# Gate row carried with each token through the expert stage

## The edit

Rows of `xs_rows`, `h_tok`, `xt` and `blank` grow from 129 to 257 numbers: token, gate row, number. ScalarE copies the gate rows into `h2_tok` ahead of the token copy, once per group. VectorE multiplies by the gate from `xt` where it copied PSUM to `yo`; since `xt` is now read until then, the load of tile k waits for `yo` of tile k-4 in place of its transpose. The multiply of the last stage goes. `c_sb` and `c_silu` move into `act_c`.

```diff
+ROW = 2 * D + 1
-        h2_t, h2_tok = sb("h2_t", [P, GT]), sb("h2_tok", [P, TG, D + 1])
+        h2_t, h2_tok = sb("h2_t", [P, GT]), sb("h2_tok", [P, TG, ROW])
...
-        xt = ring[:, 4 * P:4 * P + U * (D + 1)].rearrange("p (r d) -> p r d", r=U)
+        xt = ring[:, 4 * P:4 * P + U * ROW].rearrange("p (r d) -> p r d", r=U)
...
-        xs_rows = nc.dram_tensor("xs_rows", (SPARE + NE * P, D + 1), F32, kind="Internal").ap()
+        xs_rows = nc.dram_tensor("xs_rows", (SPARE + NE * P, ROW), F32, kind="Internal").ap()
...
             def load_tile(k):
                 row = sp.value_load(row_tab[0:1, k:k + 1], min_val=0, max_val=SPARE + (NE - 1) * P)
-                positive(sp, s["xt_read"], k - U + 1)
+                positive(sp, s["yo"], k - U + 1)
                 positive(sp, s["numbered"], k - U + 1)
                 sp.dma_start(xt[:, k % U, :], xs_rows[bass.ds(row, P), :]).then_inc(s[f"xt_in{k % U}"], 16)
...
             def c_h2tok(j):
                 filled(act, "c", C_FREED, C_BACK, j)
                 positive(act, s["scattered"], 16 * TG * j)
+                f(h2_tok[:, :, D:2 * D].rearrange("p (b t) d -> p b t d", b=GB),
+                  gate_b[:, GB * j:GB * (j + 1), :].unsqueeze(2).broadcast_to([P, GB, TG // GB, D]), ACT.Copy)
                 f(h2_tok[:, :, 0:D], CW[1][:, :].rearrange("p (t d) -> p t d", t=TG), ACT.Copy).then_inc(s["c_h2tok"], 1)
...
             def e_out(k):
                 dve.wait_ge(s["down_ps"], k + 1)
                 positive(dve, s[f"ys_out{k % 2}"], 16 * (k // 2))
-                dve.tensor_copy(yo[:, k % 2, :], bank[2][:, 0:D]).then_inc(s["yo"], 1)
+                tt(yo[:, k % 2, :], bank[2][:, 0:D], xt[:, k % U, D:2 * D], ALU.mult).then_inc(s["yo"], 1)
...
             for j in range(G):
-                rows = y_rows[:, j * TG:(j + 1) * TG, :]
                 dve.wait_ge(s[f"gathered{j}"], 16)
-                g4 = gate_b[:, GB * j:GB * (j + 1), :].unsqueeze(2).broadcast_to([P, GB, TG // GB, D])
-                tt(rows.rearrange("p (b t) d -> p b t d", b=GB), rows.rearrange("p (b t) d -> p b t d", b=GB), g4, ALU.mult)\
-                    .then_inc(s["weighted"], 1)
-                dve.wait_ge(s["weighted"], j + 1)
-                tt(x_all[:, j * TG:(j + 1) * TG, :], x_all[:, j * TG:(j + 1) * TG, :], rows, ALU.add).then_inc(s["final_sum"], 1)
+                tt(x_all[:, j * TG:(j + 1) * TG, :], x_all[:, j * TG:(j + 1) * TG, :], y_rows[:, j * TG:(j + 1) * TG, :], ALU.add)\
+                    .then_inc(s["final_sum"], 1)
```

More of the change, by code:

```diff
@@ L87, in build @@
             "gelu_done", "prod_done", "down_ps", *(f"w12_in{r}" for r in range(4)), "yo", "numbered", "row_idx", "ys_out0", "ys_out1",
-            *(f"gathered{j}" for j in range(G)), "weighted", "final_sum", "out_done",
+            *(f"gathered{j}" for j in range(G)), "final_sum", "out_done",
         )
@@ L112, in build @@
         eps_ln, eps_rms, one = sb("eps_ln", [P, 1]), sb("eps_rms", [P, 1]), sb("one", [P, 1])
-        c_sb, c_silu, c_t = sb("c_sb", [B, D]), sb("c_silu_sb", [B, D]), sb("c_t", [P, B])
+        c_t = sb("c_t", [P, B])
         gate16 = sb("gate16", [B, D])
@@ L159, in build @@
         act_c = sb("act_c", [P, 2, GT])
+        c_sb, c_silu = act_c[0:B, 0, 0:D], act_c[0:B, 0, D:2 * D]
         gate_t1, gate_t2, gate_t3 = (hid[0:B, k * D:(k + 1) * D] for k in range(3))
@@ L184, in build @@
         number, row_idx = sb("number", [P, TILES]), sb("row_idx", [P, 2], U32)
-        blank = hc[:, :, :, :].rearrange("p r h t -> p (r h t)")[:, 0:NE * (D + 1)].rearrange("p (e d) -> p e d", e=NE)
+        blank = hc[:, :, :, :].rearrange("p r h t -> p (r h t)")[:, 0:NE * ROW].rearrange("p (e d) -> p e d", e=NE)
         ring = hs[:, :, :, :].rearrange("p r h t -> p (r h t)")
@@ L435, in _ @@
             setup(pool.tensor_scalar(token[:, :], iota_k[:, :], pid[:, :], None, ALU.add))
-            setup(pool.tensor_copy(blank[:, :, D], token[:, NT + NE:NUMBERS]))
+            setup(pool.tensor_copy(blank[:, :, ROW - 1], token[:, NT + NE:NUMBERS]))
             setup(pool.tensor_scalar(region[:, :], iota_j[:, 0:NE], float(REG), None, ALU.mult))
@@ L477, in _ @@
             pool.wait_ge(s["pool_setup"], POOL_SETUP + 1)
-            pool.tensor_copy(blank[:, :, D], token[:, NT:NT + NE]).then_inc(s["pool_setup"], 1)
+            pool.tensor_copy(blank[:, :, ROW - 1], token[:, NT:NT + NE]).then_inc(s["pool_setup"], 1)
             pool.wait_ge(s["pool_setup"], POOL_SETUP + 2)
@@ L1070, in e_ext @@
                 f(ext[:, k % 2, :], bank[0][:, 0:P], ACT.Copy).then_inc(s["ext"], 1)
-                f(number[:, k:k + 1], xt[:, k % U, D:D + 1], ACT.Copy).then_inc(s["numbered"], 1)
+                f(number[:, k:k + 1], xt[:, k % U, ROW - 1:ROW], ACT.Copy).then_inc(s["numbered"], 1)
             def e_gelu(k):
@@ L1261, in c_slots @@
                 positive(dve, s["scattered"], 16 * TG * j)
-                dve.tensor_copy(h2_tok[:, :, D:D + 1].rearrange("p t o -> p (t o)"), token[:, bass.ds(j * TG, TG)])
+                dve.tensor_copy(h2_tok[:, :, ROW - 1:ROW].rearrange("p t o -> p (t o)"), token[:, bass.ds(j * TG, TG)])
                 dve.tensor_copy(slot[:, :], slot_f[:, :]).then_inc(s["c_slot"], 1)
```

## What the kernel has to compute

```python
# x: 16 x 256 tokens of 128 numbers (float32); gb: one gate row of 128 numbers per batch entry
x = x + ga * mamba_and_dense_ffn(layernorm(x) * (1 + ca) + sa)      # attention-like half
h = layernorm(x) * (1 + cb) + sb
xf = h.reshape(-1, 128)
shared = gelu(xf @ w1s) * (xf @ w2s) @ w3s
idx = argmax(xf @ Wg, axis=-1)                                      # one of 8 experts
final = 0
for e in range(8):
    y = gelu(xf @ W1[e]) * (xf @ W2[e]) @ W3[e]
    final = final + where(idx == e, y, 0)
out = x + gb * (shared + final)
```

## Where the time went without the edit

| what | value |
|---|---|
| median time | 853.6 us |
| time of the profiled execution, its span | 855.75 us, 854.0 us |
| busy: PE, DVE, ACT, POOL | 81%, 79%, 58%, 47% |
| expert loop: first and last transpose | 719.21 us, 826.26 us |
| step between two transposes where TensorE waits for nothing | 2.79 us |
| loads of token rows | 39, 64.5 KB each |
| DMA share and rate, 719 to 835 us | 0.67, 203 GB/s |
| last stage: gather issues begin, first and last VectorE operation begin | 837.18 us, 840.05 us, 850.59 us |

### Profiler output for the unedited kernel

How to read it: one execution, slowest core, us unless ns; L and a number is a source line. 1 busy time by engine, 2 the same in 40 slices (tenths; PEclk the granted TensorE clock), 3 DMA queues, 4 the chain that set the end, 5 groups by cost and what they waited for, 6 DMA issues and landing times.

```text
span 854.0 us, 9938 instructions
## 1 busy us (share of the span) xinstructions
PE 695.0 (81%) x2798; PEld 390.6 (46%) x2798; DVE 671.4 (79%) x774; ACT 498.1 (58%) x988; POOL 400.6 (47%) x273
## 2 busy tenths in 40 slices
PE   4737669879987998898799879878978663999990
PEld 2413224435443443444344344434333233999990
DVE  4389999999999999899989999998994542333335
ACT  4587657777677767678765777764442331333320
POOL 2035554566456545645664474556545022344331
PEclk9759979999999999999999999999999976999995
DMA  7344544345343533534454455335452204777757
GB/s 207 69 125 112 138 121 118 92 114 149 97 123 110 137 98 115 135 103 122 108 139 99 126 116 131 95 112 141 122 151 85 74 15 147 230 224 218 219 187 203
DMA packets 78709, 111.66 MB, mean 131 GB/s; under 512 B 8064, under 2 KB 31824, under 8 KB 78656
## 3 DMA queue, kind: packets, MB, share of 16 engines
q1 hardware_dynamic: 76128, 105.82, 45.9%
q0 software_dynamic: 2528, 5.20, 1.7%
HBM read 100.82 MB, written 10.18 MB: 130 GB/s over the span
## 4 chain that ended last, share of the span: by engine, by line
PE 32%; DVE 26%; ACT 16%; SPq 10%; issue 8%; POOL 4%; DMA 3%; DVEq 0%; POOLq 0%; ACTq 0%
DVE hs L1297 11%; PE bank L674 9%; PE bank L595 8%; DVE bx L1288 7%; ACT da L987 6%; SPq L367 4%; PE bank L660 3%; POOL hc L449 3%; PE bank L554 2%; SPq L378 2%; SPq L364 2%; PE bank L584 2%; SPq L381 2%; PE bank L668 1%; ACT tmp_c L846 1%
## 5 line engine op out<-in xcount | busy, mean ns | idle before, releaser
L449 POOL TENSOR_TENSOR hc<-hs,bcs 128x1024 f32<-128x1024 f32 x128 | 301.4, 2355 | 284.1 <-DVE bx L1288 265.5
L1297 DVE TENSOR_TENSOR_SCAN hs<-da,bx 128x1024 f32<-128x1024 f32 x128 | 292.3, 2284 | 3.2
L674 PE MATMUL bank<-hc,ident 128*128 128x512 f32 x512 | 249.3, 616 | 44.4 <-POOL hc L449 44.4
L674 PEld LDWEIGHTS bank<-hc,ident 128*128 128x128 f32 x512 | 94.8, 193 | 175.6 <-issue 103.8
L987 ACT ACTIVATE da<-dt,neg_a 128x510 f32<-128x510 f32 x256 | 163.1, 708 | 10.4 <-DVE dt L1193 6.2
L1288 DVE TENSOR_TENSOR bx<-keep,bcs 128x1024 f32<-128x1024 f32 x128 | 157.9, 1233 | 5.8 <-DVE hs L1297 0.5
L1407 DVE TENSOR_TENSOR da<-da,bank 128x512 f32<-128x512 f32 x39 | 26.8, 687 | 78.5 <-PE bank L763 78.5
L943 ACT ACTIVATE act_c<-bank 128x512 f32<-128x512 f32 x64 | 38.1, 596 | 80.2 <-PE bank L595 80.1
L763 PE MATMUL bank<-hs,a_or_experts 128*128 128x128 f32 x624 | 77.5, 278 | 0.0
L763 PEld LDWEIGHTS bank<-hs,a_or_experts 128*128 128x128 f32 x624 | 74.3, 195 | 0.0
L459 POOL DMA_INDIRECT xs_rows<-h_tok,slot x32 | 39.3, 1227 | 68.5 <-DVE slot L1263 42.0
(11 more groups left out here) (205 smaller groups left out, 912.8 us busy)
## 6 DMA issues: line engine op xcount, KB each, us to landing
bcs<-bc_rows SPq DMA_DIRECT2D x128, 512.0 KB, 4.8
a_or_experts<-in_L_ffn_W SPq DMA_DIRECT2D x86, 256.0 KB, 3.0
hs<-xs_rows SPq DMA_DIRECT2D x39, 64.5 KB
x_all<-in_L_attn_hidden_states SPq DMA_DIRECT2D x8, 256.0 KB, 5.0
keep<-ys_rows SPq DMA_DIRECT2D x8, 256.0 KB, 5.2
out<-x_all SPq DMA_DIRECT2D x8, 256.0 KB, 3.5
sh_rows<-sh_stage SPq DMA_DIRECT2D x7, 256.0 KB, 5.2
keep<-sh_rows SPq DMA_DIRECT2D x7, 256.0 KB, 4.0
```

Of the source, the lines that this page charges most:

```text
L449: pool.tensor_tensor(hc[:, n % RING_P], hs[:, n % RING_H], bcs[:, n % RING_C, 1].unsqueeze(1).broadcast_to([P, H, GT]), ALU.mult)\
L674: last = mm(Y[h][:, :], ident[:, :], hc[:, n % RING_P, h, :], start=False, stop=(n == NS - 1))
L1297: dve.tensor_tensor_scan(hs[:, n % RING_H].rearrange("p h t -> p (h t)"), da[:, n % RING_A].rearrange("p h b t -> p (h b t)"), bx[:, :], 0 ...
```

## Timing with the edit

Slower: a run takes 2.3% more time than it did.

The changed kernel takes 876.22 us (median of six runs, 869.13 to 884.47) against 853.69 us before, 22.5 us more. The ratio, with a 95% interval, is 1.0231 (1.0202 to 1.026), which is 19.7 us (17 to 22); it leaves out the one slow run (884.47 us) and is not the quotient of the two medians.

The account below looks back on a forecast made before the run. The prediction took the expert loop, in TensorE steps of 2.79 us, and the last stage of overlapping gathers, VectorE operations and stores to end the time: 853.6 + 14.5 - 1.5 + 0.5 = 867 us, range 858 to 878.

Parts of the forecast that it names:

- The step that carried the forecast: Expert loop: the load of tile k starts only when tile k-4 has left PSUM, 2.3 us are left, +14.5 us.
- One size inside that step: Expert loop: a row load of 128.5 KB in place of 64.5 KB was taken to need 3.2 us.
- The forecast step of 3.27 us: Expert loop: two steps take 2.79 + 0.49 + 0.05 + 3.2 = 6.53 us, so 3.27 us a step.
- nearly every transpose: Expert loop: with loads of 3.2 us and 2.3 us left, TensorE waits at nearly every transpose.
- The step that failed: ScalarE's gate copies, wider scatters and zero rows fall mostly into idle time: +0.5 us together.
- The last stage: Last stage: eight multiplies of 0.61 us leave VectorE, 4.9 us, of which only 1.5 us reaches the end.
- Wider scatters and zero rows: Wider scatters and zero rows fall mostly into idle time, inside the +0.5 us that also covers ScalarE's gate copies.

## Review

### Why the prediction was right in direction and low in size

- The step that carried the forecast held. It said that a load of token rows which may start only when the tile four back has left PSUM has 2.3 us left, needs more, and costs the loop 14.5 us. The loop grew from 107.0 to 122.2 us. The main cause of the slower kernel is this later start of the row loads: with the one wait changed in the kernel before, and nothing else, it took 868.27 us against 854.16 us (+14.1), and with six ring places in place of four the changed kernel fell from 876.22 to 861.72 us (-14.5; 12.5 by the ratios to before, 1.0231 and 1.0084).
- One size inside that step had the wrong reason: that 128.5 KB in place of 64.5 KB would lengthen the load to 3.2 us. The kernel with the changed wait alone, at 64.5 KB, lost as much (loop 121.9 us), and its median landing was 2.3 us against 2.4 us with the wider rows. That 3.2 us still served has luck in it: what made loads long were single late landings at either size, up to 4.3 us from issue at 64.5 KB and up to 4.7 us at 128.5 KB. The forecast step of 3.27 us came out at 122.2 / 38 = 3.22 us. The bytes are not without effect: where the loop ran at the pace of before, the loads landed in 2.5 us at 64.5 KB (gate copy alone added) and in 3.0 us at 128.5 KB (six places), which cost nothing there, as they were issued earlier. The Trainium skill, "DMA: Bandwidth & Descriptors", section "Latency and other measured facts", gives a DMA a fixed cost of about 2 us and puts most of it into the round trip that confirms the data in the target memory. The near equal 2.3 and 2.4 us at half and full size agree, while 2.5 and 3.0 us show a part that grew; no run here splits a load into parts.
- TensorE did not wait at nearly every transpose, as the prediction said, but at 21 of 38, for 0.8 us on average (17.4 us in all, the first tile's wait left out), often with one or more free steps between two stalls.
- The step that failed is the one that put ScalarE's gate copies into idle time, with 0.5 us for them, the wider scatters and the zero rows together. With the copies alone added, the kernel before took 860.54 us against 853.37 us: +7.2 us (ratio 1.0088, 1.0055 to 1.0121). Each copy lasts 0.62 us and ScalarE is 57% busy, but the copy stands ahead of the group's first gelu in ScalarE's order. VectorE multiplies that gelu's output ahead of its next scan, and waited 5.1 us in place of 2.7 us for it in seven groups. VectorE was busy 487 of the 510 us from 130 to 640 us in the kernel before, so its waits there are mostly lost time. In the profiles the scans took 602.1 to 602.5 us from first to last in the three kernels with all eight copies, and 593.1 to 598.4 us in the four with none or one. This term explains most of the gap between the forecast of 867 us and the measured 876 us (873 by the ratio).
- The last stage was forecast to give back 1.5 us and gave 0.8 us in the two profiles. Eight multiplies went, but VectorE's adds then waited for the gathers of the expert outputs (8.0 us in six waits, against 6.5 us in two before), with the DMA engines busy 0.92 of the last 10 us before and 0.97 after.
- Wider scatters and zero rows: with the ring at six places and the gate copied for one group only, the kernel took 855.82 us, a ratio of 1.0007 (0.9973 to 1.0042) to before. What they cost and what the last stage gives cancel within that interval, which is 2.3 us to one side and 3.6 us to the other. In the profiles the stretch from the last scan to the first transpose of the expert loop was 73.8 to 75.3 us in the four kernels with wide rows and 72.2 to 73.2 us in the three without, a loss of about 1 to 2 us; this was seen in one execution of each.
- With the sizes measured the sum is 14.1 (later loads) + 7.2 (gate copies) + about 1.5 (wider rows) - 0.8 (last stage) = 22 us, against 22.5 us by the medians and 19.7 us by the ratio.

### What to carry to other kernels

A buffer that gets a later reader is held longer, and its next load starts later: count from the end of the new last read to the first use of the next tile in that place, and compare it with the longest landing times in the trace, not with the median or the bytes alone. Here 2.3 us stood against loads that landed in 1.9 to 4.7 us, and two more ring places paid back 14.5 of 22.5 us. In the Trainium skill, "Perfetto Trace Analysis", section "Optimization Strategy", gaps that repeat on the engine that should be full can mean too few buffers; here TensorE's repeated waits for row loads went from 22 to 3 with the two places, the first tile's counted in both. And an operation moved to an engine that is half idle can cost its full length or more when it stands in that engine's order ahead of something that the full engine waits for: here 7.2 us for 5.0 us of copies. Whether the copy would be free at another place in ScalarE's order was not run.

### What the runs showed that was not expected

- With the later start, twice the bytes in a row load left its median landing time nearly unchanged (2.3 and 2.4 us), and the whole loop too (121.9 and 122.2 us), in kernels that moved 181 and 200 GB/s in this stretch. Where the loop ran at full pace it was 2.5 us at 204 GB/s with the narrow rows and 3.0 us at 226 GB/s with the wide ones, and there it cost nothing: with six places the loop took 105.3 us, 1.7 us less than before the change.
- A 0.62 us operation on ScalarE, once in each of eight groups, 5.0 us in sum, cost 7.2 us (4.7 to 10.3 by the interval), more than VectorE's longer waits for the gelu output (2.4 us). VectorE's waits for the last state sum of a group rose too, by 1.7 us in six groups; how the copy lengthens them was not tested.
